# A second level of seven products inside the hidden layers of an attention + FFN kernel

**Trace summary.** The page is one execution under the profiler, slowest core; times in us unless marked ns, Lnnn a source line. Parts: engine busy times, 40 slices in busy tenths (PEclk is TensorE's granted clock), DMA queues, the critical chain, the costliest instruction groups (busy, mean ns, idle before and its releaser), DMA issues.

```text
span 2843.3 us, 38184 instructions; the slowest of 8 cores (2836.3 to 2843.3 us)
## 1 busy us (share of the span) xinstructions
PE 2810.6 (99%) x13362; PEld 1286.9 (45%) x13362; DVE 1418.5 (50%) x2119; ACT 659.4 (23%) x1055; POOL 226.4 (8%) x432
## 2 busy tenths in 40 slices
PE   8999999999999999999999999999999999999998
PEld 3444444454444444444444444444444444444443
DVE  2333444467874444464444426885444464444414
ACT  2322332363331111111111203331111111111101
POOL 1000000100000000000000010000000000000000
PEclk9999999999999999999999999999999999999999
DMA  9442346764445555545555575444555554555554
GB/s 192 76 74 43 58 80 106 128 188 84 81 80 88 89 89 86 87 83 88 90 89 85 104 130 134 82 82 82 89 88 85 87 89 82 89 88 86 87 119 111
DMA packets 120361, 268.53 MB, mean 94 GB/s; under 512 B 56304, under 2 KB 56688, under 8 KB 119920
## 3 DMA queue, kind: packets, MB, share of 16 engines
q0 software_dynamic: 61632, 223.37, 46.8%
q1 hardware_dynamic: 55808, 34.06, 5.0%
q10 hardware_dynamic: 2736, 8.65, 1.0%
HBM read 466.88 MB, written 12.58 MB: 169 GB/s over the span
## 4 chain that ended last, share of the span: by engine, by line
PE 98%; DMA 1%; DVE 0%; SPq 0%; issue 0%; ACT 0%; DVEq 0%; ACTq 0%
PE ps L696 53%; PE ps L620 9%; PE ps L460 8%; PE ps L430 8%; PE ps L586 8%; PE ps L638 6%; PE ps L536 2%; PE ps L707 2%; PE ps L508 1%; DMA wkf<-wk 1%; PE ps L498 1%; PE pst L443 1%; DMA ptb<-psb 0%; PE pst L481 0%; SPq L321 0%
## 5 line engine op out<-in xcount | busy, mean ns | idle before, releaser
L748 DVE TENSOR_TENSOR wadd<-wb 128x1536 bf16<-128x1536 bf16 x248 | 237.1, 956 | 703.7 <-PE ps L696 663.0
L696 PE MATMUL ps<-hid,wadd 128*128 128x512 bf16 x1984 | 509.1, 379 | 0.0
L696 PE MATMUL ps<-fadd,wsub 128*128 128x512 bf16 x1984 | 468.7, 379 | 0.0
L696 PE MATMUL ps<-fsub,wb 128*128 128x512 bf16 x1984 | 468.7, 379 | 0.0
L696 PEld LDWEIGHTS ps<-fadd,wsub 128*128 128x128 bf16 x1984 | 194.1, 98 | 234.1
L696 PEld LDWEIGHTS ps<-fsub,wb 128*128 128x128 bf16 x1984 | 194.1, 98 | 234.1
L696 PEld LDWEIGHTS ps<-hid,wadd 128*128 128x128 bf16 x1984 | 194.1, 98 | 234.1
L1152 ACT COPY tmp<-ps 128x512 f32<-128x512 f32 x62 | 36.3, 586 | 1008.9 <-PE ps L696 1008.9
L620 PE MATMUL ps<-x1fm,wb 128*128 128x512 bf16 x1152 | 253.5, 379 | 1.6 <-DVE y L924 1.6
L696 PE MATMUL ps<-fadd,wadd 128*128 128x512 bf16 x992 | 254.6, 379 | 0.0
L460 PE MATMUL ps<-rxk,ptb 128*128 128x512 bf16 x1088 | 246.7, 379 | 6.6 <-DVE oacc L903 4.8
(11 more groups left out here) (122 smaller groups left out, 2357.2 us busy)
## 6 DMA issues: line engine op xcount, KB each, us to landing
wb<-h1t POOLq DMA_DIRECT2D x128, 512.0 KB, 5.1
wb<-h2t POOLq DMA_DIRECT2D x128, 512.0 KB, 5.1
wb<-wblk POOLq DMA_DIRECT2D x64, 512.0 KB, 5.1
rxt<-xkt POOLq DMA_DIRECT2D x32, 512.0 KB, 12.5
rxk<-xk POOLq DMA_DIRECT2D x32, 512.0 KB, 12.5
wb<-w3t POOLq DMA_DIRECT2D x24, 512.0 KB, 5.4
xqt<-xqtok ACTq DMA_DIRECT2D x16, 512.0 KB, 3.8
out<-z SPq DMA_DIRECT2D x16, 512.0 KB, 2.7
```

The lines of the kernel that those rows point to most:

```text
L696: x = e.matmul(ps[:, (n % 8) * 512:(n % 8 + 1) * 512], wf[:, wi, k, :], af[:, ai, 4 * q + k, :], start=(q == 0 and k == 0), stop=(q == 3 a ...
L748: e.tensor_add(out=self.wadd[hp % 2][:], in0=raw[:, 0:3], in1=raw[:, 1:4]).then_inc(s["wsum"], 1)
```

**Starting point.**

- time, median of 3 runs (lowest to highest): 2845.09 us (2844.32 to 3278.61)
- the profiled execution's own time: 2844.89 us
- its span, slowest core: 2843.3 us
- TensorE matmuls busy: 2810.6 us (99%), 13362 instructions
- VectorE busy: 1418.5 us (50%)
- ScalarE busy: 659.4 us (23%)
- VectorE busy between 1055 and 1400 us, hidden layers: 176.32 of 345.00 us, TensorE 345.00
- granted TensorE clock, all cores: 0.998 to 0.999

**Task.**

```python
def _L0_attn_ref(x, W):                       # x: (2, 8192, 1024)
    kv = x @ W.T
    K, V = (kv[..., :d], kv[..., d:])
    scores = jnp.einsum('bqd,bkd->bqk', x, K) + mask     # causal, no scaling
    attn = jax.nn.softmax(scores, axis=-1)
    return x + jnp.einsum('bqk,bkd->bqd', attn, V)

def _tlin(x, w, s):                           # w: entries -1, 0, 1
    return jnp.einsum('bsi,oi->bso', x, w) * s
h = silu(_tlin(h, w1, w1_s)) * _tlin(h, w2, w2_s)        # 1024 -> 4096
h = gelu(_tlin(h, h1, h1_s))                             # 4096 -> 4096
h = gelu(_tlin(h, h2, h2_s))                             # 4096 -> 4096
return _tlin(h, w3, w3_s)                                # 4096 -> 1024

x = _layernorm(x + attn(x));  x = _layernorm(x + ffn(x))
```

**Modification.** For row pairs 2 to 9 of both hidden layers (u = 1 to 4, each two row pairs), M4 is no longer computed by 16 matmuls of 512 columns for each row pair. For two row pairs together, W22 (A11 - A21) is itself split in two in rows, inner blocks and tokens, and computed by seven products of 256 columns. It has two weight pieces of its own (kind "K"), laid out by the host and loaded ahead of the two row pairs (kind "I", six products each). VectorE builds the sums and differences of A11 - A21 once per layer and half (six instructions), and joins the seven small products into the tiles `kout` in eight instructions of 256 columns. Two smaller edits: the last three P x products of the attention go to other PSUM banks (`O_BANK`), and ScalarE instead of SyncE issues the first eight x blocks.

```diff
+INNER = (1, 2, 3, 4)
+O_BANK = [{NPAIR - 3: 0, NPAIR - 2: 2}.get(p, 4) for p in range(NPAIR)]
...
-    + [("h", t, g, i, q) for g in range(2) for i in range(16) for q in range(4)]
+    + [x for g in range(2) for i in range(16) for x in (
+        ([("k", t, g, i // 2, q) for q in range(2)] if i % 2 == 0 and i // 2 in INNER else [])
+        + [("h", t, g, i, q) for q in range(4)])]
...
+def products(v):
+    return {"S": (0, 1, 2, 3, 4, 5, 6), "K": (0, 1, 2, 3, 4, 5, 6), "I": (0, 2, 3, 4, 5, 6), "P": (0, 1, 2, 3)}[kind_of(v)]
...
+    def second_level(self, e, t, g, u, q):
+        raw = self.weights(x).rearrange("p (b k f) -> p b k f", b=4, k=4)
+        v, q = set_piece(x)
+        self.wait_cast(e, x)
+        n = SUM_AT[v, q]
+        e.wait_ge(s["wsum"], 2 * n + 2)
+        e.wait_ge(s["kform"], 6 * (2 * t + g + 1))
...
+        for j in products(v):
+            if q == 0:
+                self.wait_read(e, BEFORE[v, j])
...
+            for k in range(4):
...
+                i = e.matmul(self.bank(v, j)[:, 0:256], wf[:, wi, k, :], a,
+                             start=(q == 0 and k == 0), stop=(q == 1 and k == 3))
+            i.then_inc(s["h_mm"], 1)
...
+    def weight_sums(self, e, x):
+        self.wait_cast(e, x)
+        n = SUM_AT[set_piece(x)]
+        if n >= 2:
+            e.wait_ge(s["h_mm"], done(*SUMMED[n - 2]))
+        e.tensor_add(out=self.wadd[n % 2][:], in0=raw[:, 0:3], in1=raw[:, 1:4]).then_inc(s["wsum"], 1)
+        e.tensor_sub(out=self.wsub[n % 2][:], in0=raw[:, 0:2], in1=raw[:, 2:4]).then_inc(s["wsum"], 1)
...
+            for n in range(AT["h", t, 0, 0, 0], AT["dn", t, 0, 0]):     # VectorE's order
+                x = PIECES[n]
...
+                if after[0] in "hk" and kind_of(set_piece(after)[0]) != "P":
+                    self.weight_sums(e, after)
+                if kind == "k" and q == 1:
+                    self.second_level_combine(e, t, g, i)
+                elif kind == "h" and q == 3 and kind_of(v) != "P":
+                    self.combine(e, t, g, i)
+                if kind == "h" and i == 1:
+                    for f in ((0,), (1, 2), (3, 4), ())[q]:
+                        self.second_level_form(e, t, g, f)
...
     def values(self, e, p):
-        if p >= 1:
-            e.wait_ge(s["acc"], p)
+        if O_BANK[p] == 4:
+            before = max([x for x in range(p) if O_BANK[x] == 4], default=-1)
+            if before >= 0:
+                e.wait_ge(s["acc"], before + 1)
+        else:
+            e.wait_ge(s["expd"], p + 2)
+            e.wait_ge(s["negm"], p + 2)
...
     def sync_program(self, e):
-            e.dma_start(out=self.xqf[o][:], in_=self.d_xq[0, o // 4][:, o % 4, :]).then_inc(s[f"first{o}"], 16)
...
     def scalar_program(self, e):
+        for o in range(3):
+            self.first_block(e, o)
```

More of the change, by code:

```diff
@@ L94, with kind_of, pieces, _sums @@
 A_FORM = [("raw", A22), ("sub", 1), ("sub", 0), ("raw", A11), ("add", 1), ("add", 2), ("add", 0)]
-PLAIN = (16, 48)
-PLAIN_TILES = [((2, A12), (3, A22)), ((0, A11), (1, A21)), ((2, A11), (3, A21)), ((0, A12), (1, A22))]
[L101 to L113, removed]
+SETS = []
+for _t in range(2):
+    for _g in range(2):
+        for _i in range(16):
+            _inner = _i // 2 in INNER
+            if _inner and _i % 2 == 0:
+                SETS.append((_t, _g, "K", _i // 2))
+            SETS.append((_t, _g, "I" if _inner else "P" if _g == 1 and _i == 0 else "S", _i))
+NSET = len(SETS) // 2
+SET_OF = {((t, g, "K", i) if kind == "K" else (t, g, "H", i)): v for v, (t, g, kind, i) in enumerate(SETS)}
+PLAIN_TILES = [((2, A12), (3, A22)), ((0, A11), (1, A21)), ((2, A11), (3, A21)), ((0, A12), (1, A22))]
+def kind_of(v):
+    return SETS[v][2]
+def products(v):
+    return {"S": (0, 1, 2, 3, 4, 5, 6), "K": (0, 1, 2, 3, 4, 5, 6), "I": (0, 2, 3, 4, 5, 6), "P": (0, 1, 2, 3)}[kind_of(v)]
+def pieces(v):
+    return 2 if kind_of(v) == "K" else 4
+def _sums(f):
+    out = [0]
+    for v in range(len(SETS)):
+        out.append(out[-1] + f(v))
+    return out
+HMM = _sums(lambda v: pieces(v) * len(products(v)))
+COPIED = _sums(lambda v: {"S": 3, "K": 3, "I": 2, "P": 0}[kind_of(v)])
+COMB = _sums(lambda v: 0 if kind_of(v) == "P" else 8)
+GELU = _sums(lambda v: 0 if kind_of(v) == "K" else 4)
+SUMMED = [(v, q) for v in range(len(SETS)) if kind_of(v) != "P" for q in range(pieces(v))]
+SUM_AT = {x: n for n, x in enumerate(SUMMED)}
+BEFORE = {}
+LAST = []
+_last = {}
+for _v in range(len(SETS)):
+    for _j in products(_v):
+        BEFORE[_v, _j] = _last.get((7 * _v + _j) % 8)
+    for _j in products(_v):
+        _last[(7 * _v + _j) % 8] = (_v, _j)
+    if _v % NSET == NSET - 1:
+        LAST.append(dict(_last))
+assert 7 * NSET % 8 == 0
+def done(v, q):
+    return HMM[v] + (q + 1) * len(products(v))
+def hidden(t, g, i):
+    return SET_OF[t, g, "H", i]
+def set_piece(x):
+    return SET_OF[x[1], x[2], "K" if x[0] == "k" else "H", x[3]], x[4]
 UP7 = tuple(range(3, 30, 2))
@@ L231, in __init__ @@
         self.fsub = at("fsub", RQ_O, [128, 2, 16, 512], BF16)
+        self.kform, self.kout = [], []
+        for g, slots in enumerate(((0, 4, 5, 3), (0, 1, 2, 3))):
+            o = [A_O + 16 * KB1 * x for x in slots]
+            self.kform.append([at(f"kform{g}{f}", o[f] + 10 * KB1, [128, 8, 256], BF16) for f in range(4)]
+                              + [at(f"kform{g}{4 + f}", o[f] + 14 * KB1, [128, 4, 256], BF16) for f in range(2)])
+            self.kout.append([at(f"kout{g}{r}", o[2 + r] + 14 * KB1, [128, 512], F32) for r in range(2)])
         self.z = at("z", RQ_O, [128, 8, 1024], F32)
@@ L402, in wait_second_forms @@
         s = self.s
-        e.wait_ge(s["h_mm"], piece_count(128 * t + 60 + i // 4))
+        e.wait_ge(s["h_mm"], done(hidden(t, 0, 15), i // 4))
         e.wait_ge(s["gelu"], 4 * (32 * t + i + 1))
@@ L530, in tensor_program @@
                 e.wait_ge(s["expd"], NPAIR)
+            if m < 2:
+                e.wait_ge(s["acc"], NPAIR - 2 + m)
             if m >= 2:
@@ L559, in tensor_program @@
                 for i in range(16):
+                    if i % 2 == 0 and i // 2 in INNER:
+                        for q in range(2):
+                            self.second_level(e, t, g, i // 2, q)
                     for q in range(4):
@@ L639, in up_products, with wait_read @@
             i.then_inc(s["up_mm"], 1)
-    def wait_bank(self, e, n):
+    def wait_read(self, e, product):
         s = self.s
-        if n < 8:
+        if product is None:
             return
[L646 to L650, removed]
+        v, j = product
+        if kind_of(v) == "P":
+            e.wait_ge(s["gelu"], GELU[v] + j + 1)
             return
-        f = forms_before(r)
@@ new lines, in second_level @@
+    def second_level(self, e, t, g, u, q):
+        s = self.s
+        x = ("k", t, g, u, q)
+        raw = self.weights(x).rearrange("p (b k f) -> p b k f", b=4, k=4)
[4 more added lines that the diff above has]
+        e.wait_ge(s["kform"], 6 * (2 * t + g + 1))
+        late = self.fsub[:, 1].rearrange("p (q h l) c -> p h q l c", h=2, l=2)
+        for j in products(v):
+            if q == 0:
+                self.wait_read(e, BEFORE[v, j])
+            wk, wi = W_FORM[j]
+            wf = {"raw": raw, "add": self.wadd[n % 2], "sub": self.wsub[n % 2]}[wk]
+            ak, ai = A_FORM[j]
+            for k in range(4):
+                c = 4 * q + k
+                if ak == "raw":
+                    h, half = {A22: (1, 0), A11: (0, 1)}[ai]
+                    a = late[:, h, c // 2, c % 2, half * 256:(half + 1) * 256]
+                elif ak == "add" or ai == 0:
+                    a = self.kform[g][ai if ak == "add" else 3][:, c, :]
+                else:
+                    a = self.kform[g][4 + q][:, k, :]
+                i = e.matmul(self.bank(v, j)[:, 0:256], wf[:, wi, k, :], a,
+                             start=(q == 0 and k == 0), stop=(q == 1 and k == 3))
+            i.then_inc(s["h_mm"], 1)
@@ L669, in seven_products @@
             e.wait_ge(s["gelu"], 4 * (32 * t + 4 * q + 4))
-        if r in PLAIN:
-            self.plain_products(e, r, q, raw, PLACE[g])
+        if kind_of(v) == "P":
+            self.plain_products(e, v, q, raw, PLACE[g])
             return
-        e.wait_ge(s["wsum"], 2 * (4 * forms_before(r) + q + 1))
+        sums = SUM_AT[v, q]
+        e.wait_ge(s["wsum"], 2 * sums + 2)
         if i == 0 and g == 0:
@@ L680, in seven_products @@
             e.wait_ge(s["fsub1"], 2 * (16 * t + 4 * q + 4))
-        for j in range(7):
-            n = 7 * (32 * t + 16 * g + i) + j
+        for j in products(v):
+            n = 7 * v + j
             if q == 0 and i == 0 and g == 0:
@@ L687, in seven_products @@
             elif q == 0:
-                self.wait_bank(e, n)
+                self.wait_read(e, BEFORE[v, j])
             wk, wi = W_FORM[j]
-            wf = {"raw": raw, "add": self.wadd[hp % 2], "sub": self.wsub[hp % 2]}[wk]
```

(138 more changed lines are left out.)

64 lines of the change are left out of this document (34 added, 30 removed).

**Forecast.** The prediction took TensorE's gapless matmuls to bound the kernel where the change acts. Terms of -13.8 + 21 - 5 gave about +2 us, so 2846 us, with 8 chances in 10 for 2833 to 2860 us.

**Outcome.** Run time went up by 1.1%.

The kernel after is slower: 1.0108 of the kernel before, with a 95% interval of 1.0091 to 1.0124. Its profiled execution took 2877.23 us. (Disturbed executions, in which one die ran at a lower clock, are left out of the ratio: 3093.4 and 3372.56 us of the four of after, 3278.61 us of the four of before.)

The account below looks back on a forecast made before the run.

Parts of the forecast that it names:

- a ring of weight buffers that comes round too slowly for small pieces: Hidden layers: three buffers leave two small pieces, 6.05 us, to hide 7.3 us from load issue to end of sums.
- one credit: Attention's end and start: the two other edits give back 4 and 1 us of waits of 4.8 and 14.0 us.
- The gain by columns: Hidden layers, TensorE: 512 matmuls removed, 110.5 us, against 896 half-width ones added, 96.7 us; gain 13.8 us, all on the path.
- the new idle time: First full piece behind each pair of small ones ready about 1.3 us late, sixteen times, 21 us in all.
- a return of 7.3 us: Weight ring: from a load's issue 5.7 us to the start of the sums, then 1.6 us until the two sums end.
- the joining of the row pair ahead: VectorE, 5.7 us: holds up the second small piece's sums by about 1 us, coming out of the same 1.3 us.
- The 5 us that the two other edits were to give back: Part of the waits at the attention's end, 4 of 4.8 us, and of the start, 1 of 14.0 us.
- The strongest rival: Small pieces want loads twice as fast; landing doubles to 11 us, sets wait some 6 us, about 2930 us; over 2% slower: 0.03.

**Why the prediction was wrong.**

The prediction said 2846 us, no change, within 2833 to 2860 us; the kernel took 2877 us, 1.1% above before. The mechanism it named, a ring of weight buffers that comes round too slowly for small pieces, is the one that the runs show. Its size was too small, and one credit did not exist.

The main cause of the slowdown: each of the 16 sets of two small weight pieces keeps TensorE for 8.64 us (mean of all cores), 2.42 us longer than the 6.22 us that such a set took where nothing held it up. Weights come through a ring of three buffers. The time from the start of the first small piece, which frees the buffer of the full piece before it, to prepared weights for the full piece behind the set is the return of a buffer, and the other two buffers hold only 6.1 us of work in that time. In each of the 16 sets on all 8 cores the set lasted as long as this return.

The hidden layers add up, by the starts of the matmuls on the six cores that have all records: 1554.0 us before, less 110.5 us for the 512 matmuls removed, plus 97.7 us for the 896 small ones, plus 37.4 us of waiting in the sets and just behind them, plus 2.5 us of short waits elsewhere, is 1581.1 us, what these cores took. With the small pieces in buffers of their own and loaded a row pair ahead, for half of the sets, those sets took 7.24 us on all cores while the others stayed at 8.85 us; the hidden layers took 1571.7 us instead of 1581.6, and the kernel 1.0082 of before instead of 1.0108. With their sums made ahead of the joining as well, the first of them took 6.22 us, and the kernel 1.0056.

Point by point:

- The gain by columns, 13.8 us, was nearly right. 512 matmuls of 512 columns went, 110.5 us, and the 896 of 256 columns take 97.7 us, not 96.7: they follow one another at 0.109 us, slightly more than half of 0.216. The gain is 12.8 us. The Trainium skill says in "TensorE: Matmul & The Clock Gate", section "Wait — 56ns, not 53.3ns?", that each matmul has a fixed cost of about 2.5 ns beside its columns at the full clock; the trace agrees (0.2158 us for 512 columns, 0.109 us for 256).

- The step that failed is the new idle time, 1.3 us for each of 16 sets, 21 us in all; it measured 37.4 us, 2.3 us a set. The 1.3 us came from a return of 7.3 us, counted from the issue of the load to the end of the sums. That stretch was nearly right: 5.74 us to the landing, 0.16 us to the start of the sums and 1.56 us for the sums are 7.46 us in the mean. What was left out is both ends: 0.92 us from the set's first weight load to the issue, and 0.25 us from the end of the sums to TensorE's next weight load. Together they are the 8.64 us. The first of the two stood in the trace of the kernel before. There the piece whose start frees the buffer begins 0.7 us ahead of the issue at 1201.06 (timeline before: start us, length us, engine, line, what):

```profile
1200.35 1.03 PE L696 MATMUL ps<-hid,wadd 128*128 128x512 bf16 x4
```

- The landing did not grow with the small pieces: 5.74 us for the loads that TensorE waits for, 5.66 us for all loads of the hidden layers before, in the mean of the eight cores. But it varies, and now the variation reaches TensorE. The cores' means of this landing ran from 5.27 to 6.04 us, and with them the sets from 8.18 to 8.96 us.

- The prediction had the joining of the row pair ahead, which holds up the sums of the second small piece, come out of the same 1.3 us. That was right in kind. With the joining narrowed to 64 columns the first small piece fell from 4.97 to 3.56 us, the second grew from 3.67 to 5.01 us, and their sum kept 8.57 us. Once the loads were made early, the joining was the whole rest, 1.0 us a set, the size that was forecast.

- The 5 us that the two other edits were to give back were not there. With them undone the kernel was at 1.0116 of before, with them at 1.0108, intervals that overlap nearly whole. The edit of the PSUM banks at the attention's end took away 4.8 us of waits, but on four cores (1, 2, 4, 6) the values weights land just then: core 2 waited 5.32 us for them instead, and its clock was at half for 6.8 us about the restart. It began the hidden layers 1.8 us later than before. The edit of the first loads gained nothing either: on core 2 the first matmul came at 12.32 us after and 12.18 us before, in the mean of the cores at 11.1 and 10.8 us.

- The strongest rival, a landing doubled to 11 us and 2930 us in all, did not come: the longest landing that a first full piece waited for was 6.96 us.

The slowest core adds a little to the mean. Core 2 has 1585.4 us in the hidden layers, 31.4 us more than before; with the 1.8 us ahead of them this is, within 0.1 us, the whole 33.1 us that the core lost. The eight cores, 7 us apart before, were 23 us apart: the hidden layers took 1573.1 to 1587.9 us, and they began 838.3 to 852.1 us into the span (843.2 to 849.6 before), both by when a core's own loads landed.

The Trainium skill's page "DMA: Bandwidth & Descriptors", section "Latency and other measured facts", says that the memory's latency rises from 0.2 us on average to 2 us at high load, and that a transfer's fixed cost follows it. A spread like that from 5.01 to 6.96 us would fit, but no run here varied the load on the memory alone. The spread was there before the change too, so the small pieces do not make it; what does is open.

**What to carry to other kernels.**

When work is cut into smaller pieces fed through a ring, compare two times: the return of a buffer, from the last use of what it held to prepared data that the consumer can start on (here 7.8 to 9.8 us, 8.64 in the mean), and the work that the other buffers hold (here 6.1 us, 12.1 before). Count the return between two uses in the trace, with the release, the issue, the landing on the worst core and the preparation, not from the issue on. And a wait removed just ahead of a load's landing is only moved to that load.

**What the runs showed of the hardware that was not expected.**

TensorE's granted clock fell behind single stops of a few microseconds, also in the middle of dense work. On core 2 after, the granted clock went to the lower level (1.2 GHz) while TensorE stood its 5.32 us for the values weights, and stayed there for 6.8 us in all; the mean of 567 to 580 us was 0.74. It fell again, for 3.4 us, after a set with two waits, a load landing in 6.96 us behind one of them. Stretches of core 2 (length us, busy us of each engine, granted clock, DMA share, GB/s):

```profile
1053.00:1058.00 5.00, 3.22 (x28) 2.63 (x28) 1.59 (x3) 1.12 (x3) 0.53 (x1) 1.00 0.95 170
1058.90:1062.30 3.40, 3.40 (x10) 1.19 (x9) 3.09 (x8) 0.00 (x0) 0.00 (x0) 0.50 0.74 140
```

There 49 recorded matmuls took 12.42 us instead of the 10.74 us of the stretches around them, 1.7 us more. The waits in the other 15 sets of this core cost no clock, and no other core's clock fell in the hidden layers. Two waits of about 1.2 us with a small piece between them (2.2 us the longest on this core) mostly cost none, while one longer stop in their place did more often: with the joining narrowed, where most of the wait of a set comes in one stop (33.9 us in 16 stops on the slowest core, 4.6 the longest), the clock fell 22 times in the hidden layers of the eight cores, each time for 3.4 us. So this run's hidden layers took 1583.8 us, more than the 1581.6 of the kernel after, though its sets were a little shorter. The Trainium skill's "TensorE: Matmul & The Clock Gate", section "HAM oscillation — how this bites in real kernels", tells of matmuls that restart at half rate behind a wait for a transfer; these rows agree in kind.
